# Idle POOL writes between the indirect DMAs of an audio tower with a mixture of experts

## The edit

`pause` writes zeros into four otherwise unused columns (`idle`) and then waits on POOL until that write has been counted on a semaphore. It stands behind the second and the fourth indirect DMA of each token tile in chunks 2 and 3, and behind the two result DMAs of each pair.

```diff
+        idle = sb("idle", [P, 4])
...
+        paused = sem("paused")
...
+            pauses = itertools.count(1)
+
+            def pause():
+
+                pool.memset(idle[:, :], 0.0).then_inc(paused, 1)
+                pool.wait_ge(paused, next(pauses))
+
             def scatter(c, t):
...
                 for j in range(TOPK):
                     pool.indirect_dma_start(xs, bass.IndirectOffsetOnAxis(ap=idx[:, c * NT + t, j:j + 1], axis=0), xn2[2 * c + t // HT][:, t % HT, :], None,
                                             bounds_check=NE * R - 1, oob_is_err=False).then_inc(scat[c], 16)
+                    if c >= 2 and j % 2 == 1:
+                        pause()
...
                 for j in range(2):
                     pool.indirect_dma_start(yr, bass.IndirectOffsetOnAxis(ap=yidx[:, p % YB, j:j + 1], axis=0), ys[:, p % YB, j, :], None,
                                             bounds_check=TOK * TOPK - 1, oob_is_err=False).then_inc(y_out[p % YB], 16)
+                pause()
```

More of the change, by code:

```diff
@@ L1 @@
+import itertools
 from contextlib import ExitStack
```

## What the kernel has to compute

```python
h = tok(x)                                  # 2048 tokens x 256
h = h + attn(layernorm(h))                  # 16 heads, sequences of 16 tokens
n = layernorm(h)
scores = sigmoid(n @ router.T)
tidx, tw = top4_of_top2_groups(scores + e_bias)   # per token: 4 experts, 4 weights
h = h + sum_over_4(tw * (silu(n @ gate[e].T) * (n @ up[e].T)) @ down[e].T)
      + shared_experts(n)
```

## Baseline

| | before |
|---|---|
| median of three runs | 383.77 us (378.59 to 386.71) |
| the profiled execution's own time | 383.29 us |
| its span | 381.5 us |
| TensorE matmul busy | 315.0 us, 83% of the span |
| VectorE busy | 193.5 us, 51% |
| ScalarE busy | 192.3 us, 50% |
| POOL busy | 173.4 us, 45%, 213 instructions |
| mean granted TensorE clock | 0.888 of full speed |
| packets of the queue of the indirect DMAs | 6912, 17.32 MB, 12.7% of 16 engines' span |

### One profiled run, no edit

How to read it: one execution, slowest core, us unless ns; L and a number is a source line. 1 busy time by engine, 2 the same in 40 slices (tenths; PEclk the granted TensorE clock), 3 DMA queues, 4 the chain that set the end, 5 groups by cost and what they waited for, 6 DMA issues and landing times.

```text
span 381.5 us, 9234 instructions
## 1 busy us (share of the span) xinstructions
PE 315.0 (83%) x3203; PEld 251.6 (66%) x3203; DVE 193.5 (51%) x685; ACT 192.3 (50%) x393; POOL 173.4 (45%) x213
## 2 busy tenths in 40 slices
PE   3986697998789767984672989899889987989996
PEld 1664475875656555533562979789778877977475
DVE  2414479877767857862421654233222336667252
ACT  1587787538787732432011645466444554654213
POOL 0321301417773555475375354645556545556500
PEclk9999868599686966999595799989999999989999
DMA  7399000002211221132633466664435578994162
GB/s 215 102 354 393 7 3 0 3 2 66 97 62 51 72 76 62 36 111 88 194 116 131 145 200 202 188 186 144 143 111 145 149 205 270 325 304 153 10 240 83
DMA packets 30015, 51.91 MB, mean 136 GB/s; under 512 B 5515, under 2 KB 21136, under 8 KB 29969
## 3 DMA queue, kind: packets, MB, share of 16 engines
q1 hardware_dynamic: 20880, 31.91, 27.0%
q0 software_dynamic: 6912, 17.32, 12.7%
q10 hardware_dynamic: 2176, 2.10, 1.6%
HBM read 29.53 MB, written 23.86 MB: 140 GB/s over the span
## 4 chain that ended last, share of the span: by engine, by line
PE 59%; ACT 10%; issue 9%; SPq 7%; DVE 6%; another core or an unknown queue 6%; POOL 2%; DMA 1%; ACTq 0%; POOLq 0%; DVEq 0%
PE banks L609 14%; PE banks L618 7%; PE banks L576 5%; PE banks L515 5%; PE banks L505 4%; ACT keo L741 4%; PE banks L597 3%; PE banks L466 2%; PE banks L444 2%; ACT xn L722 2%; SPq L413 2%; SPq L401 2%; PE banks L436 2%; PE banks L642 2%
## 5 line engine op out<-in xcount | busy, mean ns | idle before, releaser
L1288 POOL DMA_INDIRECT yr<-ys,yidx x80 | 81.0, 1013 | 71.1 <-ACT ys L782 47.1
L609 PE MATMUL banks<-xts,wgu 128*128 128x128 f32 x640 | 86.7, 283 | 17.0 <-issue 16.7
L609 PEld LDWEIGHTS banks<-xts,wgu 128*128 128x128 f32 x640 | 79.4, 197 | 21.2 <-issue 21.0
L1268 POOL DMA_INDIRECT xs<-xn,idx x64 | 63.1, 986 | 43.8 <-issue 19.6
L1201 DVE TENSOR_TENSOR hb<-g_s,banks 128x256 f32<-128x256 f32 x40 | 16.8, 419 | 71.7 <-ACT g_s L817 63.7
L618 PE MATMUL banks<-ffn,hb 128*128 x160 | 43.9, 399 | 1.6 <-issue 1.6
L817 ACT ACTIVATE g_s<-banks 128x256 f32<-128x256 f32 x40 | 15.6, 390 | 57.8 <-remote 29.7
L776 ACT ACTIVATE xts<-banks 128x512 f32<-128x512 f32 x40 | 24.0, 602 | 31.8 <-issue 15.4
L618 PEld LDWEIGHTS banks<-ffn,hb 128*128 128x128 f32 x160 | 28.5, 199 | 5.2 <-issue 2.8
L576 PE MATMUL banks<-xn2t,ffn 128*128 128x512 f32 x64 | 28.7, 597 | 1.8 <-issue 1.7
L741 ACT ACTIVATE keo<-banks,bk_e,hmask 128x256 f32<-128x256 f32 x64 | 30.0, 583 | 0.3 <-PE banks L480 0.3
(11 more groups left out here) (185 smaller groups left out, 507.2 us busy)
## 6 DMA issues: line engine op xcount, KB each, us to landing
xb<-xs SPq DMA_DIRECT2D x80, 136.0 KB
yl<-yr SPq DMA_DIRECT2D x16, 512.0 KB, 4.8
ffn<-ffn_w SPq DMA_DIRECT2D x18, 384.0 KB, 7.9
xs<-zero SPq DMA_DIRECT2D x17, 136.0 KB, 6.5
out_t<-out_s ACTq DMA_DIRECT2D x8, 256.0 KB, 4.7
yr<-ys,yidx POOLq DMA_INDIRECT x80
x_s<-x_t SPq DMA_DIRECT2D x8, 128.0 KB, 3.0
xs<-xn,idx POOLq DMA_INDIRECT x64
```

The costliest lines, as they stand in the source:

```text
L609: last = pe.matmul(gu_bank(p)[:, j, a, :], wgu[:, p % HB, j, (a * KD + k) * P:(a * KD + k) * P + P], xts[:, p % XT, j, k, :], start=k == 0 ...
L1268: pool.indirect_dma_start(xs, bass.IndirectOffsetOnAxis(ap=idx[:, c * NT + t, j:j + 1], axis=0), xn2[2 * c + t // HT][:, t % HT, :], None, ...
L1288: pool.indirect_dma_start(yr, bass.IndirectOffsetOnAxis(ap=yidx[:, p % YB, j:j + 1], axis=0), ys[:, p % YB, j, :], None, bounds_check=TOK ...
```

## On the chip

The edit saved 5.5% of the run time.

| | before | after |
|---|---|---|
| median of ten runs | 385.36 us (378.59 to 389.69) | 362.22 us (358.19 to 363.59) |
| ratio | | 0.945, 95% interval 0.938 to 0.953 |
| span of the profiled execution | 381.5 us | 362.2 us |
| TensorE matmul busy | 315.0 us, 83% | 308.1 us, 85% |
| POOL busy | 173.4 us, 45% | 178.9 us, 49% |

The kernel became 23.1 us faster by the medians, 19.3 us by the two profiled spans.

A forecast was written before the change was run, and what follows sets the result against it. Where the change acts, TensorE's pairs and what feeds them were taken to set the time, not POOL's throughput. Of 26 us at best, 60% (16 us) less about 2 us gave 383.8 - 14 = 370 us, between 350 and 387.

The forecast's parts named there:

- 26 us as the best that could come back: Last chunk's rows and pair loop together: some 10 us and most of 16.7 us regained, 26 us at best.
- some 10 us under the last chunk's rows: Last chunk's sixteen row DMAs: of 16 us in waits of 9.44 and 6.51 us, some 10 may come back.
- 16 of 16.7 us of idle time before matmuls: Pair loop: TensorE's stops inside gate and up groups sum to 16.7 us, and most may come back.
- took 2 us off: Added POOL time on the path, about 2 us, subtracted from the counted gain of 16 us.
- The term that was mis-sized is the 60%: Share of the 26 us best case, in rows and pairs, that was counted as gain: 16 us.
- The price of a pause: Each pause on POOL, in rows or pairs: estimated to cost 0.3 to 0.5 us.
- The 40 pauses behind the pairs: Pair loop: forty pauses cost 12 to 20 us, which POOL's idle time before result DMAs takes in.
- the eight in the last chunk's rows: Pauses among the last chunk's row DMAs: 2.4 to 4 us that may stand on the path.
- The way to the other side: Pauses too short, every stop stays, rows' and last pair's pauses lengthen the path: about 390 us; slower by over 2%: 0.14.

## Looking back

### Why the prediction was right

**Main cause, shown.** The forecast was 370 us, between 350 and 387, because other engines stop while POOL issues indirect DMAs one behind another, and a pause lets that drain. Measured were 362.2 us, and the mechanism held. Indirect DMAs that POOL issues one behind another at 1.28 us each slow the other engines' instructions, and the pause lowers that rate to one per 1.58 us, at which the slowing all but ends. TensorE's idle time before the matmuls of the gate and up groups of the 40 pairs fell from 16.7 to 1.0 us, and the kernel from 385.4 to 362.2 us. It is the time between the DMAs that counts, not the wait or the write: a 0.73 us operation without any wait in the pause's place removed the stops as well (367.2 us, beside 379.7 us without pauses), and one or six short writes without a wait, which left two DMAs at 2.56 and 2.67 us, gave nothing (385.5 and 382.6 us, beside 384.1 us).

**Where the gain sits.** The prediction put part of it under the last chunk's rows and the larger part into the pair loop. That held. With pauses in the rows of the last two chunks alone the kernel took 377.1 us, with pauses behind the pairs alone 368.4 us, beside 384.1 us: 7.0 and 15.7 us, which sum to the 23.1 us of the whole change within their spread. Where a part had no pauses, most of its stops stayed: 8.1 us of idle time before gate and up matmuls in the pair loop with pauses in the rows alone (8.3 us before), 6.9 us under the last chunk's rows with pauses behind the pairs alone (8.4 us before).

**The size was too small.** The prediction took 26 us as the best that could come back (some 10 us under the last chunk's rows and 16 of 16.7 us of idle time before matmuls), counted 60% of it, and took 2 us off: 14 us, against 23.1 us measured. The term that was mis-sized is the 60%: it was caution without a row behind it, and nearly all came back. In the two traces the time from the first gate and up matmul to the last fell by 25.8 us (192.6 to 348.4 us before, 195.3 to 325.3 us after). Of that, 2.7 us were lost ahead of this stretch and 3.8 us behind it, which leaves the 19.3 us between the two spans. That the 26 us came so close is partly luck. Half of the 16.7 us, 8.4 us, stands before 212 us under the last chunk's rows, which had been counted already; and the sum left out that the busy time of these matmuls would fall too, by 6.1 us (86.7 to 80.6 us). Part of that may be the clock: the mean granted clock was 0.97 of full speed from 248 to 346 us before and 1.00 from 240 to 328 us after.

**The price of a pause.** It was estimated at 0.3 to 0.5 us from small dependent POOL operations, where 0.08 us lies between two. It was 0.63 us in the rows and 0.60 us behind the pairs. Behind the write without the wait the next DMA came after 0.19 us, behind the write and the wait after 0.80 us, so most of the price is the wait. The 40 pauses behind the pairs (40 x 0.60 = 24 us) went where the prediction put them, into POOL's idle time, but they used up nearly all of it: POOL's waits for ScalarE's results before the result DMAs fell from 47.1 to 5.4 us while the loop grew shorter.

**Which pauses stand on the path.** The prediction named the eight in the last chunk's rows and allowed 2 us for them. No price of the pauses in the rows can be told from the traces: from the third chunk's first row DMA to the first gate and up matmul it took 34.9 us after and 34.5 us with pauses in the rows alone, against 34.8 us before and 33.3 us with pauses behind the pairs alone. The price shows at the end. From the last gate and up matmul to the end of the span it took 33.1 us before and 32.8 us with pauses in the rows alone, but 36.9 us after and 37.1 us with pauses behind the pairs alone. In the two kernels that have pauses behind the pairs, TensorE waits there for VectorE, 2.8 and 4.0 us; in the other two it does not. In the chain of waits after, VectorE waits for the read-back of results (6.99 us from 320.06 us), and that for a result DMA of POOL (2.25 us from 317.81 us).

**The way to the other side** was that the pauses are too short to clear what stops the engines. It is a true mechanism: with six short writes in the pause's place, which left a gap of 0.44 us behind every second DMA, almost every stop stayed (15.4 of 16.7 us); with the pause's 0.93 us almost none did. Where between the two the stops end was not measured. A pause can also be too long. With the pause of this change, two results take POOL 3.13 us (282.50 to 285.63 us in the trace after), while TensorE turns a pair in 3.09 us (1.79 for gate and up, 0.86 for down, 0.44 for the transposes). With the power operation in the pause's place two DMAs took 3.25 us, and POOL delayed the end.

**What a POOL row shows.** The Trainium skill, page "Perfetto Trace Analysis", section "DMA Instruction — SWDGE (GPSIMD)", says that the end that the profiler gives for such a DMA is the end of writing its descriptors, not of moving the data. The trace agrees: the last DMA of the third chunk's rows has a bar of 0.97 us from 184.09 us, and the chain of waits holds that DMA for 2.63 us before SyncE goes on. The Trainium skill, page "DMA: Bandwidth & Descriptors", section "Anatomy of one DMA — SWDGE (gpsimd) path", says that one can emit a lot of descriptors before the incremental cost shows up. No run here varied the number of descriptors of a DMA. What the trace before shows is a run of DMAs of 128 rows each: POOL's own row is 0.97 us at the sixth and at the sixteenth of the third chunk, so the cost of a long run does not show on POOL's row but on the other engines.

**Open.** What the engines share with POOL's DMA issue was not found. It is no buffer or semaphore of the program: VectorE's operations that wait only for each other were 1.40 us apart, and TensorE stopped in the middle of a group. Nor does the load on the DMA engines as a whole explain it: while the last chunk's rows went out, their mean busy share was 0.43 before (187 to 208 us), with the stops, and 0.67 after (186.5 to 211.5 us), without them. Something that POOL shares with VectorE alone would not do either, since TensorE, ScalarE and SyncE stop too. No run changed the size or the target of the indirect DMAs, so whether the count of DMAs or their data does it stays open.

### What to carry to other kernels

When one engine issues indirect DMAs back to back and others show short stops that no semaphore of the program explains, line the stops up with the issuing engine's timeline, and space the DMAs out; idle time on the issuing engine pays for it. Choose the spacing by two rates: long enough for the stops to end (here some 3.1 us for two DMAs; at 2.86 us on average part of them stayed), and no longer than the loop that it feeds (here 3.09 us a pair). Look at the gap in the trace, not at the number of operations put in: one write vanished in a gap that was there, six overlapped to 0.28 us, and one wait cost more than both.

### What the runs showed of the hardware that was not expected

- POOL's indirect DMAs of 128 rows, one per 1.28 us, slow VectorE, ScalarE, TensorE and SyncE at once. Dependent VectorE operations of 0.2 us started 1.40 us apart, and matmuls that come 0.11 us apart in a free group (16 in 1.79 us) came one at a time with up to 2.06 us of idle time before them. ScalarE took up a gate and up group that ended at 194.64 us at 202.92 us, and two DMA issues of SyncE that were 0.54 us apart at 229.5 us were 1.45 us apart at 243.1 us, all in the trace before.
- The dependence on the rate is steep: 15.4 us of idle time before the gate and up matmuls with two DMAs in 2.67 us, 5.1 us at a mean of 2.86 us, 1.0 us at 3.16 us.
- Six POOL writes of one column take 0.28 us together, though the rows give 0.13 us for each: they overlap.
- An indirect DMA of POOL starts 0.16 to 0.30 us after the POOL operation before it; with a wait for that operation in between, 0.78 to 0.80 us.
